# Spreading target rows from sorted nodes ahead of a score stage

## The edit

The program gains a phase, `spread_rows`, between the last projection and the scores. Since `dst` is sorted, it makes the target rows of all edges by walking the same 196 rounds with the two sides exchanged: node tiles are loaded in order, one-hot blocks come from a broadcast row of relative positions (which the setup phase now writes to DRAM), TensorE spreads node rows over the edge tiles, and ScalarE evicts and stores them. GpSimd gathers there, ahead of time, the source rows of every fourth group. The score phase loads target rows (and those source rows) with plain DMAs. In it, one PSUM tensor now serves both transposes in turn, the look-ups have two banks, ScalarE copies the transposed target rows in VectorE's place and makes two of each group's four high one-hot rows (an Abs and a Relu each). All aggregations read their eight registers with one load a round where two were used. `k.edge_done` and `k.node_left` are small tables made in setup.

```diff
                 regs = [pe.alloc_register(f"{name}_place{q}") for q in range(2 * Q)]
-                for half in (0, Q):
-                    pe.reg_load(regs[half:half + Q], k.places[0:1, 0, half:half + Q])
+                pe.reg_load(regs, k.places[0:1, 0, 0:2 * Q])
 
                 def read_places(i, j):
-                    for half in (0, Q):
-                        pe.reg_load(regs[half:half + Q], k.places[0:1, ds(i * 4 + (j + 1), 1), half:half + Q])
+                    pe.reg_load(regs, k.places[0:1, ds(i * 4 + (j + 1), 1), 0:2 * Q])
 
                 def quad(i, j):
...
+def spread_rows(nc, k, table, rel_rows, out, ahead):
+
+    ROUNDS = (GROUPS - BANKS) // BANKS
...
+        nodes = sb("nodes", [P, RING, C])
+        rel = sb("rel", [P, 2, CHUNK, Q * P], BF16)
+        onehot = sb("onehot", [P, CHUNK, Q, P])
+        kept = sb("kept", [P, BANKS, Q, C])
+        zero = sb("zero", [P, Q, C])
+        rows, got = sb("rows", [P, 2, Q], I32), sb("got", [P, 2, Q, C])
+        bank = ctx.enter_context(nc.psum_tensor("spread_bank", [P, BANKS * Q, C], F32))
+
+        with nc.Block() as block:
+            @block.gpsimd
+            def _(pool):
+                def copy_rows(i, m):
+                    if not isinstance(i, int) or i > 0:
+                        pool.wait_ge(sm[f"moved{m}"], i * (16 * Q))
+                    pool.sem_inc(sm["pass_pool"], 1)
+                    nc.gpsimd.tensor_copy(rows[:, m, :], k.src_row[:, ds(i * (2 * DEEP * Q) + (m * DEEP + DEEP - 1) * Q, Q)]).then_inc(sm["rows"], 1)
+
+                def store(i, m):
+                    pool.wait_ge(sm[f"moved{m}"], i * (16 * Q) + 16 * Q)
+                    pool.dma_start(rows_of(ahead, i * (2 * DEEP) + (m * DEEP + DEEP - 1)), got[:, m, :, :]).then_inc(sm[f"kept{m}"], 16)
+
+                def gather(i, m):
+                    if not isinstance(i, int) or i > 0:
+                        pool.wait_ge(sm[f"kept{m}"], i * 16)
+                    pool.sem_inc(sm["pass_pool"], 1)
+                    pool.wait_ge(sm["rows"], i * 2 + (m + 1))
+                    pool.sem_inc(sm["pass_pool"], 1)
+                    for q in range(Q):
+                        pool.indirect_dma_start(got[:, m, q, :], None, table[:, :], bass.IndirectOffsetOnAxis(
+                            ap=rows[:, m, q:q + 1], axis=0)).then_inc(sm[f"moved{m}"], 16)
+
+                def chunk(i, c):
+                    if not isinstance(i, int) or i * CHUNK + c >= 2:
+                        pool.wait_ge(sm["onehot"], i * (CHUNK * CHUNK) + (c - 1) * CHUNK)
+                    pool.sem_inc(sm["pass_pool"], 1)
+                    pool.dma_start(rel[:, c % 2, :, :], rel_rows[:, ds(i * (CHUNK * CHUNK * Q * P) + c * (CHUNK * Q * P), CHUNK * Q * P)]
+                                   .to_broadcast([P, CHUNK * Q * P])).then_inc(sm[f"rel{c % 2}"], 16)
+
+                def body(i):
+                    for c in range(CHUNK):
+                        chunk(i, c)
+                        if c % 2 == 0:
+                            copy_rows(i, c // 2)
+                        else:
+                            gather(i, c // 2)
+                            if c == 3:
+                                store(i, 0)
+                            elif not isinstance(i, int) or i > 0:
+                                store(i - 1, 1)
+
+                body(0)
+                with pool.Fori(1, CHUNKS // CHUNK) as i:
+                    body(i)
+                store(CHUNKS // CHUNK - 1, 1)
+                for c in range(CHUNKS % CHUNK):
+                    chunk(CHUNKS // CHUNK, c)
+                for m in range(2):
+                    pool.wait_ge(sm[f"kept{m}"], 16 * (CHUNKS // CHUNK))
+
+            @block.sync
+            def _(sp):
+                def load(i, u):
+                    g = i * DEEP + u
+                    sp.wait_ge(sm["summed"], sp.value_load(k.node_left[0:1, ds(g, 1)], min_val=1, max_val=STEPS + SHIFT))
+                    sp.dma_start(nodes[:, u * Q:(u + 1) * Q, :], rows_of(table, g)).then_inc(sm[f"loaded{u}"], 16)
+
+                def arrive(i, u):
+                    sp.wait_ge(sm[f"loaded{u}"], i * 16 + 16)
+                    sp.sem_inc(sm["arrived"], 1)
+
+                def body(i, u):
+                    for lag, step in ((0, load), (2, arrive)):
+                        if live(*before_by(i, u, lag)):
+                            step(*before_by(i, u, lag))
+
+                rounds(sp, body, 2)
+
+            @block.vector
+            def _(dve):
+                nc.vector.memset(zero[:, :, :], 0.0).then_inc(sm["zeros"], 1)
+                words = [dve.alloc_register(f"spread_needs{q}") for q in range(2)]
+                least = [dve.alloc_register(f"spread_least{q}") for q in range(2)]
+
+                def read_needs(at):
+                    dve.reg_load(words, k.needs[0:1, at, 0:2])
+                    for to, of in zip(least, words):
+                        dve.reg_alu(to, of, 1, ALU.max)
+
+                def chunk(i, c):
+                    dve.wait_ge(sm[f"rel{c}"], i * 16 + 16)
+                    for j in range(CHUNK):
+                        at = i * (2 * CHUNK) + (c * CHUNK + j)
+                        ready = dve.snap(least[0], min_val=1, max_val=ET)
+                        arrived = dve.snap(least[1], min_val=1, max_val=GROUPS)
+                        dve.sem_inc(sm["pass_dve"], 1)
+                        dve.wait_ge(sm["arrived"], arrived)
+                        dve.sem_inc(sm["pass_dve"], 1)
+                        dve.wait_ge(sm["ready"], ready)
+                        dve.sem_inc(sm["pass_dve"], 1)
+                        dve.wait_ge(sm["summed"], i * (2 * CHUNK * Q) + ((c * CHUNK + j) * Q + 1))
+                        nc.vector.tensor_scalar(onehot[:, j, :, :], rel[:, c, j, :].rearrange("p (q e) -> p q e", q=Q), k.pid[:, 0:1], None, ALU.is_equal)\
+                          .then_inc(sm["onehot"], 1)
+                        read_needs(ds(at + 1, 1))
+
+                read_needs(0)
+                with dve.Fori(0, CHUNKS // 2) as i:
+                    for c in range(2):
+                        chunk(i, c)
+                for c in range(CHUNKS % 2):
+                    chunk(CHUNKS // 2, c)
+
+            @block.tensor
+            def _(pe):
+                t = nc.tensor
+                for u in range(BANKS):
+                    t.matmul(bank[:, u * Q:(u + 1) * Q, :], k.zeros_b[0:1, 0:P], k.zeros_b[0:1, :], start=True, stop=True)\
+                     .then_inc(sm["cleared"], 1)
+                pe.sem_inc(sm["summed"], SHIFT)
+                regs = [pe.alloc_register(f"spread_place{q}") for q in range(2 * Q)]
+                pe.reg_load(regs, k.places[0:1, 0, 0:2 * Q])
+
+                with pe.Fori(0, CHUNKS) as i:
+                    for j in range(CHUNK):
+                        column = [pe.snap(r, min_val=0, max_val=BANKS * Q - 1) for r in regs[0:Q]]
+                        slot = [pe.snap(r, min_val=0, max_val=RING - 1) for r in regs[Q:2 * Q]]
+                        pe.wait_ge(sm["onehot"], i * CHUNK + (j + 1))
+                        for q in range(Q):
+                            t.matmul(bank[:, column[q], :], onehot[:, j, q, :], nodes[:, slot[q], :], start=False, stop=True, skip_group_check=True)\
+                             .then_inc(sm["summed"], 1)
+                        pe.reg_load(regs, k.places[0:1, ds(i * CHUNK + (j + 1), 1), 0:2 * Q])
+
+            @block.scalar
+            def _(act):
+                a = nc.scalar
+
+                def fill(u):
+                    a.activation(bank[:, u * Q:(u + 1) * Q, :], zero[:, :, :], ACT.Copy).then_inc(sm["ready"], Q)
+
+                def empty(i, u):
+                    g = i * BANKS + u
+                    if not isinstance(i, int) or i > 0:
+                        act.wait_ge(sm[f"written{u}"], i * 16)
+                    act.wait_ge(sm["summed"], act.value_load(k.edge_done[0:1, ds(g, 1)], min_val=1, max_val=STEPS + SHIFT))
+                    a.activation(kept[:, u, :, :], bank[:, u * Q:(u + 1) * Q, :], ACT.Copy).then_inc(sm["emptied"], 1)
+                    act.wait_ge(sm["emptied"], g + 1)
+                    if not isinstance(i, int) or g + BANKS < GROUPS:
+                        fill(u)
+                    act.dma_start(rows_of(out, g), kept[:, u, :, :]).then_inc(sm[f"written{u}"], 16)
+
...
+                def load_rows(i, u):
+                    g = i * DEEP + u
+                    if after(i, u, DEEP):
+                        sp.wait_ge(sm["turned_dst"], g - (DEEP - 1))
+                        sp.sem_inc(sm["pass_sp"], 1)
+                    sp.dma_start(xd[:, u, :, :], rows_of(target_rows, g)).then_inc(sm[f"dst{u}"], 16)
+                    if u == DEEP - 1:
+                        sp.dma_start(xs[:, u, :, :], rows_of(source_rows, g)).then_inc(sm[f"src{u}"], 16)
+
                 def load_sources(i, u):
                     g = i * DEEP + u
                     if after(i, u, DEEP):
```

(170 more changed lines are left out.)

32 lines of the change are left out of this document (19 added, 13 removed).

## The computation

```python
q = (node_features @ Wq.T + bq).reshape(N, H, D)
k = (node_features @ Wk.T + bk).reshape(N, H, D)
v = (node_features @ Wv.T + bv).reshape(N, H, D)
scores = jnp.sum(q[src] * k[dest], axis=-1) / jnp.sqrt(jnp.float32(D))
scores = scores + attention_mask
...
weighted = v[src] * weights[:, :, None]
out = jax.ops.segment_sum(weighted, dest, num_segments=N)
```

## Where the time went without the edit

| | |
|---|---|
| time, median of three runs | 6972.73 us (6970.16 to 6982.2) |
| time of the profiled execution | 6974.17 us |
| span of the profiled execution | 6972.6 us |
| granted TensorE clock, mean | 0.796 of full speed |
| busy: PE, PEld | 4745.4 us (68%), 3720.3 us (53%) |
| busy: VectorE (DVE) | 4297.2 us (62%) |
| busy: ScalarE (ACT) | 2451.9 us (35%) |
| busy: GpSimd (POOL) | 4258.5 us (61%) |

### Its profile

The page is one execution under the profiler, slowest core; times in us unless marked ns, Lnnn a source line. Parts: engine busy times, 40 slices in busy tenths (PEclk is TensorE's granted clock), DMA queues, the critical chain, the costliest instruction groups (busy, mean ns, idle before and its releaser), DMA issues. The chain is left out here.

```text
span 6972.6 us, 133350 instructions
## 1 busy us (share of the span) xinstructions
PE 4745.4 (68%) x26165; PEld 3720.3 (53%) x26166; DVE 4297.2 (62%) x13848; ACT 2451.9 (35%) x6084; POOL 4258.5 (61%) x4642
## 2 busy tenths in 40 slices
PE   3666666778968976536987766666666666346557
PEld 2555555556757865435765445444444444235545
DVE  4555556887635644853557757766666666665458
ACT  1555555325652124205314316711111111122149
POOL 3777774003475657667776774477777777347730
PEclk7777777999989987558999968877777777667679
DMA  1222223657969977976866527722222222124358
GB/s 28 72 75 73 73 75 103 198 170 284 349 211 321 347 242 224 340 235 207 281 211 192 170 89 246 236 70 71 69 69 69 72 69 69 49 82 117 86 182 290
DMA packets 616835, 1119.21 MB, mean 161 GB/s; under 512 B 124787, under 2 KB 133393, under 8 KB 616337
## 3 DMA queue, kind: packets, MB, share of 16 engines
q1 hardware_dynamic: 299984, 547.66, 23.3%
q10 hardware_dynamic: 183456, 334.05, 13.9%
q0 software_dynamic: 133280, 236.29, 12.7%
HBM read 675.98 MB, written 441.55 MB: 160 GB/s over the span
## 5 line engine op out<-in xcount | busy, mean ns | idle before, releaser
L520 PE MATMUL agg_bank<-agg_msgs,agg_onehot 128*128 x7840 | 1335.6, 324 | 553.9 <-DVE agg_onehot L450 432.9
L520 PEld LDWEIGHTS agg_bank<-agg_msgs,agg_onehot 128*128 128x128 f32 x7840 | 1153.8, 226 | 789.4 <-issue 785.0
L450 DVE TENSOR_TENSOR agg_onehot<-iota,rel 128x512 f32<-128x512 f32 x1176 | 811.1, 690 | 765.2 <-PE agg_bank L520 282.0
L368 POOL DMA_INDIRECT agg_msgs<-near,agg_rows x784 | 791.1, 1009 | 347.2 <-issue 208.4
L368 POOL DMA_INDIRECT agg_msgs<-y,agg_rows x784 | 789.8, 1007 | 254.3 <-issue 198.1
L564 ACT ACTIVATE agg_kept<-agg_bank 128x512 f32<-128x512 f32 x294 | 175.5, 597 | 1095.7 <-PE agg_bank L520 1086.7
L365 POOL DMA_INDIRECT agg_weight<-weights,agg_rows x392 | 409.8, 1045 | 126.1 <-issue 102.7
L1452 POOL DMA_INDIRECT mlp_xs<-in_x,mlp_rows x392 | 407.9, 1041 | 116.7 <-issue 115.8
L520 PE MATMUL agg_bank<-agg_weighted,agg_onehot 128*128 x1568 | 333.2, 381 | 214.0 <-DVE agg_onehot L450 161.5
L562 ACT ACTIVATE agg_kept<-agg_bank,inv_root 128x128 f32<-128x128 f32 x784 | 223.5, 368 | 717.7 <-PE agg_bank L520 681.5
L1748 POOL DMA_INDIRECT by_source<-score_line,score_places x392 | 388.1, 990 | 125.7 <-issue 120.5
(11 more groups left out here) (344 smaller groups left out, 11935.9 us busy)
## 6 DMA issues: line engine op xcount, KB each, us to landing
sums<-agg_kept ACTq DMA_DIRECT2D x490, 256.0 KB
agg_first<-start ACTq DMA_DIRECT2D x196, 256.0 KB
agg_first<-y ACTq DMA_DIRECT2D x196, 256.0 KB
messages<-mlp_m SPq DMA_DIRECT2D x98, 256.0 KB, 2.1
agg_first<-in_x ACTq DMA_DIRECT2D x98, 256.0 KB
agg_msgs<-messages SPq DMA_DIRECT2D x98, 256.0 KB
l_z<-sums SPq DMA_DIRECT2D x98, 256.0 KB
x<-l_o POOLq DMA_DIRECT2D x98, 256.0 KB
```

Source lines behind the costliest of these rows:

```text
L368: pool.indirect_dma_start(msgs[:, j, :], None, table[:, :], bass.IndirectOffsetOnAxis(ap=rows[:, third, j:j + 1], axis=0)).then_inc(sm[f"g ...
L450: nc.vector.tensor_tensor(onehot[:, j, :, :], k.iota[:, 0:P].unsqueeze(1).to_broadcast([P, Q, P]), k.rel[:, ds(i * (4 * Q) + j * Q, Q)].un ...
L520: t.matmul(bank[:, column[q], :], onehot[:, j, q, :], messages[:, slot[q], :], start=False, stop=True, skip_group_check=True)\
```

## Forecast, written ahead of the run

The prediction took GpSimd issue to bound the score stage. From 6,973 us: score stage -335, new stage +358, setup +5, single register load -56, giving 6,945 us, range 6,820 to 7,065 us.

## Timing with the edit

The kernel now needs 2.1% more time.

The changed kernel takes 7120.36 us (median of 8 runs, 7107.85 to 7132.23) beside 6973.7 us before: a ratio of 1.0208, 95% interval 1.0197 to 1.0219. It is slower by 147 us, and outside the predicted range.

The account below looks back on a forecast made before the run.

Parts of the forecast that it names:

- GpSimd was the limit, and stops being it: Score stage: twelve indirect transfers, about 15.4 us a group on GpSimd, fall to seven on average, 9.0 us; VectorE comes next.
- 12 us a group, 335 us saved: Score stage: estimated 12 us a group, 1,180 us in all, about 335 us less than the 1,515 us before.
- 343 us and 15 us for the new stage: New stage: 196 rounds at 1.75 us make 343 us, plus 15 us for filling, draining and the barrier.
- the broadcasts, named as a danger: New stage: rounds held up by broadcasts and register waits at 2.3 us each, 450 us, kernel near 7,060 us.
- the forecast 358 us: New stage: its whole predicted cost, 343 us of rounds and 15 us for filling, draining and the barrier.
- 55 to 60 us from the single register load: All six aggregations: 0.1 us saved over half of 1,176 rounds, 55 to 60 us in all.
- the forecast's condition that gathers must not limit: Aggregations: 0.34 us gaps before a round count for the register-load saving only where neither gathers nor VectorE limit.
- Setup, 5 us longer: Setup phase: predicted to gain some 5 us of time, added to the kernel's total.
- The way to the other side: New stage at the aggregation's 2.3 us a round, 450 us, kernel near 7,060 us; slower by over 0.2% had chance 0.35.

## Review

### Why the prediction was wrong

The kernel became 147 us slower where 28 us of gain were forecast. The main cause: the score stage, freed from GpSimd, came to rest on a dependency ring through VectorE, TensorE and ScalarE of 13.52 us a group, two thirds of it (8.98 us in the group read) TensorE's part, in a stretch with a granted clock of 0.75, and so gave back 182 us where the new stage cost 387 us. The 53 us that the single register load took off the first five aggregations did not make up for that. That the ring was the limit is shown by opening it: with VectorE's one-hot rows made ahead of the score, and nothing else altered, the changed kernel took 6900 us in place of 7120; with ScalarE's share of the one-hot rows moved into its idle time as well, 6833 us, 2% under the kernel before.

Point by point:

- **GpSimd was the limit, and stops being it: right.** Twelve indirect transfers at 1.28 us filled the 15.3 us of a group before. After the change the seven that are left cost the same each, and GpSimd's idle time ahead of the scatters went from 116 to 561 us.
- **"12 us a group, 335 us saved" in the score stage: the step that failed.** The mechanism was named (VectorE in a loop with the other engines) but its waits were mis-sized: a group took 13.52 us, and 182 us were saved. VectorE's work came out as computed, 8.3 us a group (814.53 us over 98 groups). The waits beside it are 5.2 us where 3.7 us were allowed. The forecast started from the 2.9 us a group that VectorE waited for look-ups in the trace before, of which a second bank would take a part. But in that trace TensorE also waited, 4.5 us a group, ahead of its transposes of gathered rows (the profile puts 115 us of the 440 us down to the transfers and shows no cause for the rest):

```profile
L1776 PE MATMUL score_pSrc<-ident,score_xs 128*128 128x128 f32 x392 | 144.5, 381 | 440.1 <-issue 325.5 <-DMA score_xd<-x,score_rows 114.6
```

  With the rows there early, TensorE waited for VectorE's one-hot rows in place of this; VectorE's wait for look-ups grew to 3.7 us a group, and 1.2 us for the evictions came on top. With TensorE kept at work the look-up wait was 1.2 us, so most of it was TensorE's slow turn. This term is 153 us of the 180 us by which the profiled execution ended above the forecast (the stage took 1353 us; 1,535 us before, less the 335, make 1,200).
- **The clock was left out: the part that made the waits long.** In every group TensorE waits 3.6 us for one-hot rows, and look-ups and products that follow run at the 1.2 GHz level (1.06 us for a pair of products, 0.60 us late in the group). The level was not new: the granted clock of the stage was 0.72 before the change. But then GpSimd's transfers filled the group by themselves, and in the ring TensorE's time counts. With most of the wait for one-hot rows filled by transposes whose results nothing reads, the granted clock of the stage rose from 0.75 to 0.98, a group fell to 10.68 us and the kernel took 6854 us, with order and dependencies unchanged. The Trainium skill states the rule on the page TensorE: Matmul & The Clock Gate, section "What's actually happening": an idle TensorE falls back to half its clock, and activity releases it. The trace agrees, with 0.75 in a stage that has the wait in each group and 0.98 in the one that has most of it filled. The wait for these rows is not all that goes with a low clock: with the rows made ahead of the score it was 0.6 us a group and the granted clock still 0.80, while TensorE now waited 1.7 us a group for ScalarE's copy.
- **"343 us and 15 us for the new stage": too small by 29 us.** The stage took 387 us; its 196 rounds took 374.5 us, 1.91 us each and not 1.75. The waits of that stage (engine, line, what it waited for, us in total, times, longest) show no single owner:

```profile
DVE spread_onehot L1772 <- PE spread_bank L1799: 155.9, 117, 3.7
DVE spread_onehot L1772 <- SPq L1740: 71.1, 44, 3.3
PE spread_bank L1799 <- issue: 68.5, 100, 2.5
PE spread_bank L1799 <- DVE spread_onehot L1772: 55.8, 59, 5.1
...
DVE spread_onehot L1772 <- ACT spread_bank L1808: 30.6, 21, 2.4
DVE spread_onehot L1772 <- DMA spread_rel<-rel_rows: 7.1, 2, 5.7
```

  Node tiles that arrive late (71.1 us) and banks not yet filled (30.6 us) hold single rounds up; the broadcasts, named as a danger, cost VectorE 7.1 us. The register waits, named beside them, may be in the 68.5 us that the profile gives to "issue"; no view separates them. No run tried to take these waits away. Even with the forecast 358 us the kernel would have been slower.
- **"55 to 60 us from the single register load": the size right, the place not.** Alone in the kernel before it gave 65 us (51 to 79 us by the interval of the ratio). The forecast took 0.1 us over half of the 1,176 rounds, from a gap of 0.34 us read in the fifth aggregation. The fifth gained nothing (520.9 and 522.4 us), and the first, 196 rounds, fell from 415.3 to 369.8 us, 0.23 us a round. That the sum came out is luck. The first aggregation is the one without gathers, which fits the forecast's condition that gathers must not limit; no run tests that this is the reason.
- **Setup, 5 us longer: about right.** It took 7 us more.
- **The way to the other side was named wrongly.** The forecast put it into the new stage, at 2.3 us a round; the rounds took 1.91 us, and most of the time went into the old stage.

### What to carry to other kernels

When a stage is freed from an engine that was busy without a gap, the time of the next limit need not be the busy time of the second engine plus the waits seen so far: follow one unit of work once around all engines, in the order in which each engine's program stands, and add up that path at the clock TensorE will have (here 1.1 us of evictions, 3.4 us of VectorE, 9.0 us of TensorE). In such a ring, put what the next turn needs (here the one-hot rows) ahead of what only finishes the last one (the score). A wait of TensorE that recurs in each turn can be paid twice, as wait and as slower matmuls after it: here TensorE's part of a turn took 8.98 us after an idle wait of 3.6 us, and 5.75 us where transposes filled most of it.

### What was not expected of the hardware

Extra work on TensorE made the stage faster: 36 more transposes a group, 204 us of additional matmul time in about 1,010 us of the stage, brought the kernel from 7120 to 6854 us, since the other matmuls then ran for the most part at the 2.4 GHz level (granted clock 0.98). And two loads of four words into TensorE's registers in place of one of eight cost the whole kernel 65 us. That is not an even price a round: the 196 rounds of the first aggregation paid 45.5 us, 0.23 us each, and those of the fifth nothing.
